# The seam between the dt stage and the state-space loop: another order of the same work

**Profile.** One profiled execution on the slowest core, in us unless ns is written; L12 is line 12 of the kernel. 1 busy time (PEld: TensorE's weight loads), 2 busy tenths in 40 slices (PEclk: granted clock), 3 DMA queues, 4 the chain that ended last, 5 costly groups with the idle time before them and its releaser, 6 DMA issues. The chain is left out here.

```text
span 1186.4 us, 23416 instructions
## 1 busy us (share of the span) xinstructions
PE 1018.5 (86%) x6808; PEld 892.6 (75%) x6808; DVE 780.1 (66%) x2068; ACT 710.6 (60%) x1561; POOL 484.8 (41%) x482
## 2 busy tenths in 40 slices
PE   2999999999998767999999856876349999799997
PEld 1998988988987635666677655765349999799997
DVE  4587776777776756788777747799825555355554
ACT  4556556556554359999999826666125555355553
POOL 4223223223222024445555334466724444334444
PEclk9999999999999788999999987788569999899999
DMA  5131121121110023332223219162435444333331
GB/s 165 46 89 46 45 88 44 44 88 44 44 36 1 23 75 71 72 70 65 60 60 68 37 41 288 60 196 74 140 91 151 134 130 126 91 91 99 95 97 52
DMA packets 82346, 99.07 MB, mean 84 GB/s; under 512 B 9307, under 2 KB 68194, under 8 KB 82122
## 3 DMA queue, kind: packets, MB, share of 16 engines
q1 hardware_dynamic: 72058, 74.24, 23.1%
q0 software_dynamic: 8752, 21.25, 5.1%
q10 hardware_dynamic: 1440, 2.40, 0.6%
HBM read 72.23 MB, written 27.02 MB: 84 GB/s over the span
## 5 line engine op out<-in xcount | busy, mean ns | idle before, releaser
L1607 PE MATMUL e_p_y<-w,e_gT 128*128 (+1 forms) x852 | 118.2, 275 | 0.0
L1554 DVE TENSOR_TENSOR e_g<-e_sl,e_p_h 128x342 f32<-128x342 f32 x142 | 72.6, 511 | 63.3 <-ACT e_sl L1532 57.8
L1536 ACT ACTIVATE e_gT<-e_p_gx 128x384 f32<-128x384 f32 x142 | 69.8, 491 | 63.7 <-PE e_p_gx L1597 63.7
L1532 ACT ACTIVATE e_sl<-e_p_h 128x342 f32<-128x342 f32 x142 | 64.9, 457 | 69.5 <-PE e_p_h L89 69.3
L1607 PEld LDWEIGHTS e_p_y<-w,e_gT 128*128 128x128 f32 (+1 forms) x852 | 106.1, 191 | 0.4 <-issue 0.4
L1518 POOL DMA_INDIRECT sorted_scratch<-e_xg x71 | 69.2, 974 | 91.0 <-DVE e_xg L1564 88.0
L87 PE MATMUL e_p_h<-w_hi,e_xT_hi 128*128 x284 | 104.4, 368 | 1.4 <-DVE e_g L1554 0.8
L1516 POOL DMA_INDIRECT out<-e_xg x71 | 69.0, 972 | 85.7 <-DVE e_xg L1564 78.2
L875 DVE SCALAR_TENSOR_TENSOR m_c<-m_p_x,m_vecs,m_c 128x506 f32<-128x506 f32 (+2 forms) x144 | 95.5, 736 | 5.4 <-ACT m_c L786 5.4
L1558 DVE TENSOR_TENSOR e_xT_lo<-e_p_gx,e_xT_hi 128x128 fp32r<-128x128 f32 x142 | 41.4, 292 | 86.2 <-ACT e_xT_hi L1540 85.9
L763 POOL TENSOR_TENSOR m_cum<-m_cum,m_never 128x1024 f32<-128x1024 f32 x16 | 37.8, 2359 | 133.7 <-DMA m_cum<-cum_scratch 133.7
(11 more groups left out here) (357 smaller groups left out, 3368.6 us busy)
## 6 DMA issues: line engine op xcount, KB each, us to landing
e_xg<-sorted_scratch SPq DMA_DIRECT2D x142, 130.0 KB, 2.1
m_cum<-cum_scratch SPq DMA_DIRECT2D x16, 1024.0 KB, 7.9
g_adjT<-in_adjT SPq DMA_DIRECT2D x16, 512.0 KB, 3.9
g_adj<-in_adj SPq DMA_DIRECT2D x16, 512.0 KB, 5.2
c_adjT<-in_adjT SPq DMA_DIRECT2D x16, 512.0 KB, 6.6
x_tokens<-in_x SPq DMA_DIRECT2D x16, 256.0 KB, 4.9
sorted_scratch<-nothing SPq DMA_DIRECT2D x2, 1040.0 KB, 10.2
sorted_scratch<-nothing SPq DMA_DIRECT2D x12, 130.0 KB, 2.5
```

The source lines that it names most:

```text
L1536: act.activation(gT[:, c % D3], p_gx[i % 2][:, 0:len(CH)], ACT.Copy).then_inc(q["gT_ready"], 1)
L1554: dve.tensor_tensor(g[:, i % D3], sl[:, i % 2], p_h3[i % 2][:, 0:HP], ALU.mult).then_inc(q["g_ready"], 1)
L1607: last = pe.matmul(p_y[d % 2][:, 0:P], gT[0:r, d % D3, k], w2k[:, bass.ts(e, P)], start=k == 0, stop=k == len(CH) - 1)
```

**Timings so far.**

| what | before |
|---|---|
| median of 3 runs | 1187.71 us |
| the profiled execution, its time / its span | 1188.17 us / 1186.4 us |
| TensorE busy | 1018.5 us (86%) |
| VectorE busy | 780.1 us (66%) |
| ScalarE busy | 710.6 us (60%) |
| GpSimd busy | 484.8 us (41%) |
| granted TensorE clock, mean | 0.929 |
| granted clock, 414 to 444 us / 504 to 534 us | 0.84 / 1.00 |
| ScalarE busy, 414 to 444 us / 504 to 534 us (30 us each) | 14.82 us / 28.10 us |

**Computes.**

```python
zxbcdt = x @ W_in
z, xBC, dt = jnp.split(zxbcdt, [D_INNER, D_INNER + CONV_DIM], axis=-1)
xp = jnp.pad(xBC, ((0, 0), (D_CONV - 1, 0), (0, 0)))
xBC = silu(conv_b + sum(xp[:, k:k + L, :] * conv_w[:, k] for k in range(D_CONV)))
xh, Bmat, Cmat = jnp.split(xBC, [D_INNER, D_INNER + D_STATE], axis=-1)
dt = softplus(dt + dt_bias)
dA = dt * -exp(A_log)                     # per token and head
A_cum = cumsum(dA)
# decay of token s as seen by token l >= s of the sequence: exp(A_cum[l] - A_cum[s])
Y = (C @ B^T * decay) @ (xh * dt) + xh * D
Y = rmsnorm(Y * silu(z)) * norm_w
out = Y @ W_out @ W_lin + b_lin
```

**Modification.** The first step's x product and the product of the two output weights move behind the last dt matmul on TensorE; the first step's first taps move behind the softplus pieces on ScalarE, and its later taps behind the scan on VectorE. In the first step alone the second triangle addition, into `late`, goes from POOL to VectorE, behind `xdt`, with a semaphore of its own; ScalarE waits for both.

```diff
-    EARLY = STEPS - 3
@@ gpsimd
-                    for b in range(2):
+                    for b in range(2 if s else 1):
                         out = rows[:, :, :, b] if b == 0 else late[:, s % 2]
                         pool.tensor_tensor(out, rows[:, :, :, b], never[:]..., ALU.add).then_inc(q["masked"], 1)
@@ scalar
             for s in range(STEPS):
                 act.wait_ge(q["xT_done"], s + 1)
                 act.activation(XT[:, s * S:(s + 1) * S], p_xT[s % 3], ACT.Copy).then_inc(q["XT_ready"], 1)
-                if s == EARLY + 1:
-                    first_taps(0)
-            act.wait_ge(q["w2_done"], 1)
-            for k in range(2):
-                act.activation(w_out[:, k, :], p_w2[:, k], ACT.Copy, scale=vecs[:, 15 + k:16 + k]).then_inc(q["w2_ready"], 1)
             act.wait_ge(q["dt_done"], 1)
             act.activation(absu[:], p_dt, ACT.Abs, bias=per_row[:, 0:1]).then_inc(q["abs_ready"], 1)
...
             act.activation(l_[:], e_[:], ACT.Ln, bias=1.0).then_inc(q["l_ready"], 1)
+            act.wait_ge(q["next_loaded"], 16 * len(next_weights))
+            first_taps(0)
+            act.wait_ge(q["w2_done"], 1)
+            for k in range(2):
+                act.activation(w_out[:, k, :], p_w2[:, k], ACT.Copy, scale=vecs[:, 15 + k:16 + k]).then_inc(q["w2_ready"], 1)
...
                     act.wait_ge(q["table_ready"], 4)
-                    act.wait_ge(q["masked"], 2 * (d + 1))
+                    act.wait_ge(q["masked"], 2 * d + 1)
+                    act.wait_ge(q["first_late"], 1)
@@ vector
-            later_taps(0)
             dve.wait_ge(q["abs_ready"], 1)
...
             dve.tensor_tensor_scan(out=cum_[:], data0=ones_row[:], data1=dA[:], initial=0.0, ...).then_inc(q["cum_ready"], 1)
+            later_taps(0)
             for i in range(END):
...
+                if d == 0:
+                    dve.wait_ge(cum_in[0], 16)
+                    rows = cum[:, 0].rearrange("p h (g b l) -> p h g b l", g=G, b=2)
+                    dve.tensor_tensor(late[:, 0], rows[:, :, :, 1], never[:]..., ALU.add).then_inc(q["first_late"], 1)
                 if live(s) and s:
                     later_taps(s)
@@ tensor
-                if i == EARLY:
-                    pe.wait_ge(q["next_loaded"], 16 * len(next_weights))
-                    x_product(0)
-                    for k in range(2):
-                        last = pe.matmul(p_w2[:, k], w_outT[:, k * P:(k + 1) * P], w_lin[:], start=True, stop=True)
-                    last.then_inc(q["w2_done"], 1)
             last.then_inc(q["dt_done"], 1)
+            pe.wait_ge(q["next_loaded"], 16 * len(next_weights))
+            x_product(0)
+            for k in range(2):
+                last = pe.matmul(p_w2[:, k], w_outT[:, k * P:(k + 1) * P], w_lin[:], start=True, stop=True)
+            last.then_inc(q["w2_done"], 1)
             pe.wait_ge(q["w2_ready"], 2)
```

More of the change, by code:

```diff
@@ L716, in mamba_phase @@
                  "consts w2_done w2_ready x_done first_tap taps z_done zs_ready xs_ready B_ready C_ready xh_done xdt_ready G_done "
-                 "masked dec_ready W_ready Y_done y2_ready sq_ready sqs_ready ss_done ms_ready rs_ready out_done biased x_updated skip_ready")
+                 "masked first_late dec_ready W_ready Y_done y2_ready sq_ready sqs_ready ss_done ms_ready rs_ready out_done biased x_updated skip_ready")
         q = {s: sem(s) for s in names.split()}
@@ L912, in _ @@
                     dve.tensor_tensor(xdt[:, d % 2].rearrange("p t (h e) -> p t h e", h=HEADS), p_xh.rearrange("p t (h e) -> p t h e", h=HEADS), dt, ALU.mult).then_inc(q["xdt_ready"], 1)
+                if d == 0:
+                    dve.wait_ge(cum_in[0], 16)
+                    rows = cum[:, 0].rearrange("p h (g b l) -> p h g b l", g=G, b=2)
+                    dve.tensor_tensor(late[:, 0], rows[:, :, :, 1], never[:].rearrange("p (a b l) -> p a b l", a=1, b=1).broadcast_to([P, HEADS, G, P]), ALU.add).then_inc(q["first_late"], 1)
                 if live(s) and s:
```

**Forecast.** The prediction took the chain up to ScalarE's first decays, not a busy engine, as the seam's bound. Of 5.4 us gained at the first table load it kept 4.8, giving 1182.9 us, range 1181.2 to 1185.8.

**After the run.** The edit hardly moved the run time (-0.44%).

The changed kernel took 1183.24 us (median of 6 runs, 1182.33 to 1184.09) beside 1188.3 us for the kernel before (6 runs, 1187.52 to 1189.35) in the same series. The ratio is 0.9956, with a 95% interval of 0.9943 to 0.9969: 0.44% faster, or 5.2 us. One run further down, with the new order on VectorE alone, took 1507.54 us at a granted clock of 0.643, and is left out of its median.

What follows compares the result with a forecast made beforehand.

Steps and rivals of the forecast that it cites:

- The scan was to come 6 us earlier: First step's dt chain on VectorE: scan at about 421.1 instead of 427.16 us, POOL's first addition near 432 instead of 438.
- The late triangle, taken as 1.23 us of VectorE: First step's second triangle addition, behind xdt on VectorE: estimated at xdt's 1.23 us, ending near 437.5 us.
- VectorE's share brings nothing by itself: First step's triangle: POOL alone would have done both additions near 436.7 us, so moving one to VectorE gains nothing.
- The gain is kept in the loop: Behind the first decays ScalarE hardly waits, so what they gain should be kept to the end of the stage.
- The loss at the loop's start: Second step's taps start 2 us later, TensorE reaches the next transposes 3.5 to 5 us earlier; 0.6 us lost.
- 5.4 us at the first decays: ScalarE's table load before the first decays: to start at 437.5 instead of 442.90 us, 5.4 us gained.
- The way to end slower: Loop: taps and TensorE work pushed back 2 us hold every later step, about 1189.7 us; chance of slower 0.04.

**Why the prediction was right, and which of its terms were not.**

**The main cause.** The running sums leave VectorE's scan 6.2 us earlier (7.01 instead of 13.17 us after the last operation that both kernels share), and with them the chain behind them: write, broadcast, triangle, first decays. The decisive run is the new order with all triangles left on POOL: it took 1180.18 us beside 1188.06 of the kernel before, at least the gain of the whole change (1183.24 beside 1188.3). With the order changed on TensorE and ScalarE alone the scan started no earlier, and the kernel took 1188.32 us, no gain; with it changed on VectorE alone the scan was 1.94 us earlier, and it took 1185.90 us beside 1188.02. Each part by itself runs into the other: the chain from dt to the scan needs both TensorE's last dt matmul and VectorE.

**The scan was to come 6 us earlier.** This held, at 6.2 us. POOL's first addition started at 431.13 us, where 432 had been said. (That is 431.83 if it is counted as in the kernel before, whose execution reached the seam 0.70 us later.)

**The late triangle, taken as 1.23 us of VectorE, was the mis-sized term.** It took 3.19 us, 1.96 more. VectorE began it at 435.24 us, POOL's addition for the second step had begun at 435.00 and ended at 437.34; from there to 438.43 are 1.09 us, and POOL's next addition took 3.33 us instead of 2.35. With POOL's additions for the second step made to wait for it, the same addition took 1.22 us and POOL's 2.35 and 2.36. So the first decays came 3.7 us earlier, not 5.4. The Trainium skill says in "SBUF — State Buffer", section "Who interferes with whom", that a VectorE instruction with two SBUF inputs contends with a GpSimd instruction that reads SBUF, and that "Issue order, not op shape, decides who blocks." The trace agrees: 2.10 us of wait and 1.09 us of work here; in the old order with the triangle divided, VectorE was first by 0.15 us and POOL's addition took 3.29 us.

**"VectorE's share brings nothing by itself"** was right in direction and too mild. In the new order it costs, by the traces: the third step's decays came 6.78 us early with POOL alone and 4.07 us with VectorE's share. The addition stands behind VectorE's xdt product, has to wait for POOL's addition for the second step, and pushes the second step's taps back by 2.8 us (25.06 us after the last shared operation instead of 22.24). In the old order the same division does help, 1186.00 us beside 1188.06: there VectorE was idle for 2.36 us when the sums came, and could add at once.

**The gain is kept in the loop.** This held: both kernels need 15.90 us from the third step's decays to the fourth's, ScalarE's waits before the mean square are the same 25.8 us, and the last step's decays are 4.08 us early where the third's were 4.07.

**The loss at the loop's start**, 0.6 us in the forecast, was to come because the second step's taps start 2 us later. They came 3.5 us later (25.06 us after the last shared operation instead of 21.58), and so did the next x product. It also took 5.49 us instead of 4.45, at a granted clock of 0.50 from 444 to 450 us. So TensorE reached the next transposes only 1.0 us earlier, and not 3.5 to 5; ScalarE waited 0.74 us for TensorE, and the second decays were 2.82 us early, a loss of 0.85 us.

**Something not foreseen paid this back.** TensorE's first application of the decays took 5.03 us instead of 7.70, and 1.25 us came back between the second and the third decays. In the kernel before, TensorE stood idle for 5.58 us ahead of the transposes at 453.34, and the granted clock was 0.50, its 1.2 GHz level, from 457 to 461 us, where a matmul of 256 columns took 0.63 us; in the changed kernel, with the x product later and the decays earlier, TensorE ran on from the one into the other, and the clock was 1.00, 2.4 GHz, from 452 to 458 us, where the same matmul took 0.38 us. In eight kernels the distance from the second to the third decays followed the length of this one block of matmuls (7.70, 7.47, 6.87 us gave 14.81, 14.57, 13.98) until it was short enough not to matter (5.03 us gave 13.55). The kernel before with this gap filled by idle matmuls was meant to show the clock's part directly. It didn't: two idle times of 2.1 us were left, the clock fell again, and it took 1188.17 us. So that a held clock alone would give the 1.25 us is read from the eight traces and not shown by an edit.

**The sum.** The forecast was 5.4 us at the first decays, less 0.6, so 4.8. The traces give 3.67 us at the first decays, less 0.85, plus 1.25, so 4.07. The profiled execution's span fell by 5.0 us, of which 0.70 was there ahead of the change; the remaining 0.2 us was not traced. The runs' ratio, 0.9956 (0.9943 to 0.9969), holds both 4.07 and 4.8 us. So the path was right, but that the time came within 0.4 us of the forecast is partly luck: the addition was taken 1.96 us too cheap, and the 1.25 us that came back had been left out.

**The way to end slower**, that the taps and TensorE's work, pushed back, hold every later step, didn't come. It didn't come either where the first step's taps were pushed back furthest, with the new order on VectorE alone: they began at 424.59 us, 11.84 us after the last shared operation (5.89 in the kernel before, 7.62 in the changed one), and the third decays were still 2.65 us early.

**What to carry to other kernels.**

Where a stage starts with a long chain through DRAM, put the chain's head in front of work of the same engines that isn't needed until later, on every engine that feeds it: counted at the third step's decays, the order on TensorE and ScalarE alone gave nothing here, on VectorE alone 2.65 us, and on all three 6.78. Before an operation is divided between VectorE and GpSimd, see whether both will add tensors in SBUF at the same time, and price it by what each then takes (3.19 instead of 1.22 us), not by its duration alone. Look also at the gaps on TensorE ahead of a block of matmuls that others wait for: the same block took 7.70 us behind an idle time of 5.58 us, and 5.03 where there was none. That closing such a gap pays by itself was not shown here.

**What the runs showed of the hardware.**

VectorE and GpSimd adding two SBUF tensors at once (128 x 1024, float32) ran one after the other: the later one took about its own time plus the rest of the earlier one, 3.19 instead of 1.22 us on VectorE, 3.29 and 3.33 instead of 2.35 us on GpSimd, whichever of the two came second.

In the kernel with TensorE's gap filled by idle matmuls the granted clock was 1.00 from 446 to 455 us. Up to there TensorE had been busy to 451.68 us, idle for 2.11 us, busy with transposes for 1.09 us, and idle again; this second idle time lasted 2.05 us. The clock was 0.54 from 455 to 456 us and 0.50 from 456 to 461, although the engine worked again from 456.93 on.

The same x product of the second step took 4.21, 4.51 and 5.46 us in three kernels that had the same order up to it: the changed kernel, the new order with all triangles on POOL, and the changed kernel with POOL waiting. It began at 426.96, 427.91 and 426.38 us, and the granted clock was back at 1.00 from 430, 432 and 433 us on.
